# Two attention and FFN layers on one core: output matmuls begun among the last heads, and value products spread over waits

## The edit

In the last group, the first output tile `o1` 0 moves from bank 4 to bank 0, and its first four matmuls are issued in two pairs ahead of the weighted sums of pairs 6 and 7; the other four follow where all eight stood. In the three crossings the four value products, which stood together ahead of the transposes, are divided: two stand behind the first three sets of transposes, ahead of the wait for the second half of the FFN's normalized tiles; the third stands behind that half's transposes; the fourth stands behind the second hidden chunk. ScalarE's and VectorE's parts follow this order.

```diff
+EARLY_OUT = 4
+VALUES_AHEAD = 3
@@ jobs_middle(with_weights, last)
     for t in range(TILES):
-        jobs.add(("o1", t), 4 + t)
+        jobs.add(("o1", t), 0 if last and t == 0 else 4 + t)
@@ ScalarE, last_layer
-                for h in range(HALVES):
-                    evacuate_xT(at, 3, h, xnT)
+                evacuate_xT(at, 3, 0, xnT)
                 layer0_inputs(at)
+                evacuate_xT(at, 3, 1, xnT)
@@ VectorE, gelu
+                        if m == 1:
+                            layer0_values(at, range(VALUES_AHEAD, TILES))
@@ VectorE, layer0_values
-            def layer0_values(at):
-                for t in range(TILES):
+            def layer0_values(at, tiles):
+                for t in tiles:
@@ VectorE, the loop over the groups
-                layer0_values(crossings[g])
+                layer0_values(crossings[g], range(VALUES_AHEAD))
                 gelu(crossings[g], g)
@@ TensorE, last_hidden
-                for h in range(HALVES):
-                    pe.wait_ge(xn_ready, ln * TILES + 2 * h + 2)
-                    transpose_xn(at, 3, h, xn)
+                pe.wait_ge(xn_ready, ln * TILES + 2)
+                transpose_xn(at, 3, 0, xn)
                 for h in range(HALVES):
                     transpose_xn(at, 0, h, xn0)
+                for t in range(2):
+                    layer0_values(at, t)
+                pe.wait_ge(xn_ready, ln * TILES + TILES)
+                transpose_xn(at, 3, 1, xn)
+                for t in range(2, VALUES_AHEAD):
+                    layer0_values(at, t)
                 for h in range(HALVES):
                     pe.wait_ge(*is_drained(at, ("xT3", h)))
                 for m in range(FC1):
                     product(at, ("f", m), psum(at, ("f", m))[:], [(w1_s[:, c, m * P:(m + 1) * P], xnT[:, c, :]) for c in range(KC)])
+                    if m == 1:
+                        for t in range(VALUES_AHEAD, TILES):
+                            layer0_values(at, t)
@@ TensorE, fp4_and_layer1
+            def early_out(at, pairs):
+                key = ("o1", 0)
+                for p in pairs:
+                    if p == 0:
+                        wait_free(at, key)
+                    pe.matmul(psum(at, key)[:, 0:DM], c1[:, p, 0:P], wo1_s[:, p, :], start=(p == 0), stop=False)
...
                         layer0_keys(next_at, [p + 2 - PAIRS])
+                    else:
+                        early_out(at, range(2 * (p + 2 - PAIRS), 2 * (p + 3 - PAIRS)))
                     layer1_weighted(at, p)
...
-                    wait_free(at, key)
-                    for p in range(PAIRS):
+                    begun = EARLY_OUT if t == 0 and next_at is None else 0
+                    if not begun:
+                        wait_free(at, key)
+                    for p in range(begun, PAIRS):
                         if t == 0 and p >= PAIRS - 2:
                             pe.wait_ge(*is_drained(at, ("pv1", p)))
@@ TensorE, the loop over the groups
                 fp4_and_layer1(middles[g], g, crossings[g])
-                for t in range(TILES):
-                    layer0_values(crossings[g], t)
                 last_hidden(crossings[g], g * 4 + 4)
```

More of the change, by code:

```diff
@@ L137, in jobs_last_out, with jobs_middle @@
         jobs.add(("o2", h), 6 + h)
-def jobs_middle(with_weights):
+def jobs_middle(with_weights, last):
     jobs = Jobs()
@@ L253, in xattn_ffn_twice @@
     for g in range(GROUPS):
-        middles.append(next_pass(jobs_middle(g == 0)))
+        middles.append(next_pass(jobs_middle(g == 0, g == GROUPS - 1)))
         if g < GROUPS - 1:
@@ L1064, in layer0_heads @@
                             dve.wait_ge(values_loaded, 16 * 2)
-                            layer0_values(at)
+                            layer0_values(at, range(TILES))
                     for i in round_units0(r):
```

## The program it belongs to

```python
x = x + _L0_xattn_ref(_layernorm(x), ctx, ctx, Wq, bq, Wk, bk, Wv, bv, Wo, bo)   # 16 heads of 16
x = x + _L0_ffn_ref(_layernorm(x), w_gate, w_up, w_down)                         # blockwise FP4, SiLU gate, 704 wide
x = x + _L1_xattn_ref(_layernorm(x), ctx, ctx, mask, W_Q, W_K, W_V, W_O)         # 16 heads of 64, masked
x = x + _L1_ffn_ref(_layernorm(x), w1, b1, w2, b2)                               # 1024 wide, fixed-point piecewise-linear GELU
```

## The kernel as it stood

| | before |
|---|---|
| median of three runs | 930.56 us |
| the profiled execution: its time, its span | 930.45 us, 928.6 us |
| TensorE matmuls (PE) busy | 900.4 us, 97% |
| TensorE weight loads (PEld) busy | 603.2 us, 65% |
| VectorE (DVE) busy | 669.0 us, 72% |
| ScalarE (ACT) busy | 601.4 us, 65% |
| GpSimd (POOL) busy | 203.9 us, 22% |
| chain that ended last, by engine | PE 71%, DVE 15%, ACT 9%, issue 3%, DMA 1% |
| granted TensorE clock | full in every slice |

### Profiler output for the unedited kernel

The page is one execution under the profiler, slowest core; times in us unless marked ns, Lnnn a source line. Parts: engine busy times, 40 slices in busy tenths (PEclk is TensorE's granted clock), DMA queues, the critical chain, the costliest instruction groups (busy, mean ns, idle before and its releaser), DMA issues.

```text
span 928.6 us, 16209 instructions
## 1 busy us (share of the span) xinstructions
PE 900.4 (97%) x5610; PEld 603.2 (65%) x5610; DVE 669.0 (72%) x2179; ACT 601.4 (65%) x1671; POOL 203.9 (22%) x316
## 2 busy tenths in 40 slices
PE   6899999999999999999999999999999999999998
PEld 3555575767665567577675567666757565757686
DVE  5999883763889786475598978366478988837468
ACT  3887426972789634795378943499267984369735
POOL 3211002862000000476000000077400000028500
PEclk9999999999999999999999999999999999999999
DMA  9500000000000010000000010000000000000000
GB/s 293 212 1 2 29 1 23 2 1 1 1 1 25 1 28 24 1 2 2 1 0 11 15 29 1 23 1 2 1 0 1 19 7 1 1 0 2 2 1 23
DMA packets 14560, 18.35 MB, mean 20 GB/s; under 512 B 3088, under 2 KB 11664, under 8 KB 14480
## 3 DMA queue, kind: packets, MB, share of 16 engines
q1 hardware_dynamic: 12288, 15.40, 5.0%
q10 hardware_dynamic: 2064, 1.91, 0.7%
q0 software_dynamic: 128, 0.01, 0.0%
HBM read 15.21 MB, written 2.10 MB: 19 GB/s over the span
## 4 chain that ended last, share of the span: by engine, by line
PE 71%; DVE 15%; ACT 9%; issue 3%; DMA 1%; POOL 0%; SPq 0%; DVEq 0%; ACTq 0%
PE bank L1238 27%; PE bank L1253 9%; PE bank L1512 6%; PE bank L1598 6%; PE bank L1492 5%; PE bank L1344 5%; ACT ring L668 4%; PE bank L1400 3%; DVE row_max L1045 3%; PE bank L1377 3%; ACT ring L712 2%; PE bank L1467 1%; PE bank L1478 1%; ACT ring L553 1%; PE bank L1562 1%
## 5 line engine op out<-in xcount | busy, mean ns | idle before, releaser
L460 POOL TENSOR_TENSOR rstd<-var_eps,minus_half 128x2 f32<-128x2 f32 x32 | 23.3, 734 | 535.4 <-DVE var_eps L883 535.4
L478 POOL TENSOR_TENSOR ring<-ring,row_inv 128x256 f32<-128x256 f32 x192 | 112.1, 612 | 95.4 <-DVE row_inv L1140 95.4
L553 ACT ACTIVATE ring<-bank 128x512 f32<-128x512 f32 x224 | 123.6, 612 | 14.3 <-PE bank L1253 14.1
L1253 PE MATMUL bank<-ident_s,ring 128*128 128x128 f32 x768 | 105.0, 279 | 5.1 <-DVE ring L1053 2.6
L1253 PEld LDWEIGHTS bank<-ident_s,ring 128*128 128x128 f32 x768 | 82.8, 141 | 39.2 <-issue 15.7
L712 ACT ACTIVATE ring<-ring,row_max 128x256 f32<-128x256 f32 x192 | 95.1, 497 | 17.3 <-DVE row_max L1133 17.3
L668 ACT ACTIVATE ring<-bank,row_max 128x256 f32<-128x256 f32 x192 | 88.2, 496 | 4.1 <-DVE row_max L1045 4.1
L1133 DVE CUSTOM_DVE_ANT_0 ring<-bank,maskbias 128x256 f32<-128x256 f32 x192 | 70.7, 420 | 23.4 <-issue 23.4
L1045 DVE TENSOR_REDUCE row_max<-bank 128x2 f32<-128x512 f32 x128 | 79.3, 681 | 4.2 <-PE bank L1377 3.4
L1238 PE MATMUL bank<-wgu_s,act_s 128*128 128x352 f32 x256 | 78.4, 459 | 0.0
L1238 PE MATMUL bank<-ctxT_s,wk_s 128*128 128x512 f32 x160 | 76.4, 600 | 0.0
(11 more groups left out here) (190 smaller groups left out, 1747.9 us busy)
## 6 DMA issues: line engine op xcount, KB each, us to landing
x_s<-x SPq DMA_DIRECT2D x4, 512.0 KB, 3.9
ctxT_s<-ctxT SPq DMA_DIRECT2D x4, 512.0 KB, 4.2
w_s<-w SPq DMA_DIRECT2D x2, 1024.0 KB, 16.2
out<-act_s SPq DMA_DIRECT2D x16, 128.0 KB, 1.7
wk_s<-wk SPq DMA_DIRECT2D x1, 1024.0 KB, 13.5
wv_s<-wv SPq DMA_DIRECT2D x1, 1024.0 KB, 14.9
wq_s<-wq SPq DMA_DIRECT2D x1, 1024.0 KB, 16.4
wo_s<-wo SPq DMA_DIRECT2D x1, 1024.0 KB, 17.5
```

The costliest lines, as they stand in the source:

```text
L478: ins = pool.tensor_tensor(probs1[i % PRING1][:, a, :], probs1[i % PRING1][:, a, :], row_inv[:, i, a:a + 1].to_broadcast([P, SEQ]), ALU.mult)
L553: act.activation(probsT[u % TRING][:, :, :].rearrange("p a q -> p (a q)"), psum(at, key)[:], ACT.Copy).then_inc(drain(at, key), 1)
L1253: ins = pe.transpose(psum(at, key)[:, c * SEQ + a * P:c * SEQ + (a + 1) * P], tile[:, a, c * P:(c + 1) * P], ident_s[:])
```

## On the chip

Run time stayed within half a per cent, down by 0.3%.

| | before | after |
|---|---|---|
| median | 930.60 us (8 runs, 930.33 to 930.88) | 927.78 us (8 runs, 927.45 to 928.29) |
| ratio to before, 95% interval | | 0.997 (0.9961 to 0.9979) |
| the profiled execution's span | 928.6 us | 926.0 us |
| PE busy | 900.4 us | 900.5 us |
| chain that ended last | PE 71%, DVE 15%, ACT 9% | PE 76%, DVE 13%, ACT 8% |

The kernel is 2.8 us faster with the same work: TensorE is busy for the same 900 us. So idle time has gone. The start of each crossing (the stretch where the last FFN of one group is interleaved with the first attention of the next) and the two last pairs of heads show where.

A forecast was written before the change was run, and what follows sets the result against it. TensorE was taken as the bound where the change acts, apart from short waits on its own copies. 930.56 - 1.1 (three crossings) - 1.65 (last group) = 927.8 us, range 927.0 to 928.8.

The forecast's parts named there:

- The last group: Before the weighted products of pairs 6 and 7, two output matmuls of 0.44 us fill each 0.78 us idle gap: -1.65 us.
- The crossings: At each of three crossings, the first FFN chunk comes equivalently 0.35 to 0.4 us earlier: -1.1 us in all.
- the size of the idle time: At a crossing's start, TensorE's own work takes 5.25 us of 5.64, so about 0.4 us is idle.
- that nothing of it would stay: In the new crossing order, TensorE's work reaches 450.32 and normalized tiles land at 450.19, hence hardly a wait.
- the first chunk start at the end of the third value: In the crossing, the copy ends near 451.5 under the third value, and the first FFN chunk starts near 451.65.
- The fourth value: In the crossing, one value of 0.86 us is still owed when the first chunk starts, making that start equivalent to 452.5.
- VectorE's add of that value's bias: In the crossing, VectorE's displaced add falls into the long stretch where ten products keep TensorE busy.
- The way to slower: Late normalized tiles or copy cost each crossing 0.86 + 0.45 us of cover, 3.9 in all: about 932.8 us; slower given 0.03.

## Afterwards

### Why the prediction came out right, and which steps of it did not

**The total.** Forecast 927.8 us from 930.56; measured 927.78. The main cause is idle time of TensorE that now holds work it had to do anyway: 1.70 us in front of the last two pairs of heads of the last group, and 0.39 us in each of three crossings. Either part alone keeps its gain to the end (1.72 us with the last group's part alone, 1.26 with the crossings' alone).

**The last group: forecast 1.65, measured 1.70 in the trace.** The reasoning was that TensorE (PE) sat idle before the weighted sums of each of the last two pairs, waiting for ScalarE's copies, that two output matmuls of 0.44 us fit into each gap, and that three left over still cover the copy of the last pair. All of it held, and 1.73 us left the output tiles where 0.03 spilled over. The profile showed 0.78 us idle at each pair, and 0.87 us of matmuls fitted, since the shown end of a matmul overlaps the next: from the start of pair 6's transposes to the output tiles the time went only from 9.63 to 9.66. The gap was nearly full: with all four matmuls in the first gap the kernel took 928.59 us, and with six spread over both it took 927.99, with 0.34 us of new waiting for the copy of the last pair. So two matmuls fill each gap. The cover, the work that runs under the last pair's copy, was not at its limit: the copy needs about 0.77 us of it by the run with six (one matmul of 0.43 and 0.34 of waiting), which two matmuls would give; five matmuls ahead were not run.

**The crossings: forecast 0.35 to 0.4 each, measured 0.39.** The reasoning was that two values ahead of the wait for the normalized tiles, and one behind the transposes of these tiles, keep TensorE busy while the other engines normalize and copy. In the old kernel's time the copy was forecast to end near 451.5 and the FFN's first chunk to start at 451.65. They came at 451.18 and 451.28, and as TensorE entered this crossing 0.35 us earlier than before (432.80 and 433.15), that is 451.53 and 451.63. The gain came the way that was forecast. That its size fits so closely is partly luck, as two misses cancel.

**What failed: the size of the idle time, and that nothing of it would stay.** The prediction put TensorE's idle time in a crossing at about 0.4 us, which its gain would nearly use up. The step took the 5.64 us between two entries of the chain, which begin where the releaser let go and not where the product starts. By PE's timeline the stretch lasts from 447.07 to 452.88, 5.81 us; in it are 3.46 of values and 4 sets of transposes at 0.435, so 0.61 us was idle. With the change 0.23 us stays idle. TensorE waits 0.14 us for the normalized tiles behind the first two values, the first transpose after that wait takes 0.06 us longer than the others, and 0.03 us is waiting for the copy, below.

**What was missed: one value is slightly too short to cover the copy.** The prediction let the first chunk start at the end of the third value, 0.15 us after the copy. It starts 0.10 us after the end of the copy, and that is also the distance with no value behind the last transposes, where it surely waits. From the end of the transposes to the chunk the copy needs 0.90 us (0.20 before it, 0.60, and 0.10 behind it), and the value lasts 0.865. So TensorE waits 0.03 us, and the first matmul after the wait takes 0.50 us until the next one begins, in place of 0.43. With the fourth value put directly behind the third, both losses are gone: every crossing was 0.10 us shorter (36.48 against 36.58) and the kernel took 927.34 us. The fourth value was booked at 0.86 us wherever it stands, and it takes that between the hidden chunks too (454.79 to 455.65). VectorE's add of that value's bias among the GELU cost TensorE nothing, as forecast (the six chunks behind it took 10.30 us with it and without it), but the place among the chunks gains nothing, and there the value is missing as cover.

**The way to slower.** The prediction's was that the last normalized tiles or the copy of their transposes would come too late for the cover, at 1.3 us a crossing. The danger is real but smaller: with no value behind the last transposes each crossing took 37.26 us, 0.29 more than before the change, and the kernel 929.56. The page "Perfetto Trace Analysis" of the Trainium skill, section "Matmuls", advises that independent groups of matmuls rotate through PSUM banks so that the evacuation of one overlaps the matmuls of the next. The traces agree: the copy costs 0.90 us with nothing beside it (0.73 of it shown idle), 0.03 with one value beside it, and none with two.

### What to carry to other kernels

Where the bounding engine waits for a copy of its own product, look for independent work that is due soon, and put in as much as the gap holds and no more: the gain is the gap that closes, not the work that moves. Leave behind enough of it to cover the next copy; in the last group three matmuls (1.3 us) covered a copy of 0.60 us and one did not. Count the cover from where the engine could go on to where the dependent product starts, and not by the copy alone: in the crossings a copy of 0.60 us wanted 0.90 us of work, and one value of 0.865 just missed it. Measure gaps on the engine's own timeline rather than from the chain's entries.

### What the runs showed of the hardware

A crossing's interval on TensorE is repeatable to 0.01 us inside one execution and between kernels (36.96 or 36.97 with the old order in two kernels, 36.58 or 36.59 in each crossing of four). The longer stretches between crossings vary a little more, from 186.91 to 186.99 us, and the time before the first crossing varied between 208.8 and 209.8 us from one profile to another. So effects of 0.1 us inside a short stretch can be read from one trace, which the medians don't separate.

The first matmul after a wait took longer until the next one began than the same matmul without a wait. For a matmul with 512 columns it was 0.50 us in the kernels where the FFN's first chunk waited for a copy (before, with the change, and with no value behind the last transposes), and 0.43 where it didn't wait; for a transpose with 128 columns 0.17 against 0.11. Why was not tried.
